# A graph transformer on one core: expert rows stored as finite numbers and signs of infinities, and added by multiply-adds

## The diff under test

The experts store rows twice as wide: the finite numbers (0 where the row is NaN or infinite) and, beside them, a value that is -1 for plus infinity, +1 for minus infinity, and 0 otherwise. The router also prepares `beyond`, -10000 where the token's weight is above 0. The second layer adds both halves to `X` by one multiply-add each. Gathers have five buffers instead of two; the scatters come after all gathers, one more of them in this block and one fewer in the next; the loops over tile pairs in this phase are unrolled.

```diff
-SENT1 = (250, 420, 780, 829, ET)
+SENT1 = (250, 420, 780, 830, ET)
...
+    def pairs(self, eng, first, end, step):
+        if self.unrolled:
+            for i in range(first, end):
+                step(i)
+        else:
+            with eng.Fori(first, end, 1) as i:
+                step(i)
...
+                v.tensor_scalar(k.beyond[:, :], k.weight[:, :], 0.0, -1.0e4, ALU.is_gt, ALU.mult)
...
-        y = ph.sb("y", [P, NT, D])
+        parts = 2 if parted else 1
+        y = ph.sb("y", [P, NT, parts * D])
...
-                        wait_past(pe, y_ok, g * NT + (m - 1))
+                        wait_past(pe, taken, g * NT + (m - 1))
...
+                def part(g, s, m, n):
+                    v, link = nc.vector, Chain(dve, chain, g * (NT * 2) + m * 2)
+                    whole, finite, side = raw[m % 2][0:n, :], y[0:n, m, 0:D], y[0:n, m, D:2 * D]
+                    v.tensor_tensor(whole, ps_y[m % 2][0:n, 0:D], sb2[s][0:n, :], ALU.add).then_inc(taken, 1)
+                    dve.wait_ge(taken, g * NT + m + 1)
+                    link(v.tensor_scalar(finite, whole, -FMAX, FMAX, ALU.max, ALU.min))
+                    v.tensor_single_scalar(over[m % 2][0:n, :], whole, FMAX, ALU.is_gt)
+                    link(v.tensor_tensor(same[m % 2][0:n, :], whole, finite, ALU.is_equal))
+                    v.scalar_tensor_tensor(out=side, in0=whole, scalar=-FMAX, in1=over[m % 2][0:n, :], op0=ALU.is_lt, op1=ALU.subtract)
+                    v.tensor_tensor(finite, finite, same[m % 2][0:n, :], ALU.mult).then_inc(y_ok, 1)
...
-        got = [ph.sb(f"got{b}", [P, D]) for b in range(2)]
-        fin, ind = ph.sb("fin", [P, D]), ph.sb("ind", [P, 3, D])
-        tok = Tokens(nc, k, ph)
+        RING1 = 5
+        got = [ph.sb(f"got{b}", [P, 2 * D]) for b in range(RING1)]
+        tok = Tokens(nc, k, ph, unrolled=True)
...
                 for t in range(NB):
-                    if t >= 2:
-                        pool.wait_ge(got_used[t % 2], t // 2)
-                    pool.indirect_dma_start(out=got[t % 2][:, :], out_offset=None, in_=k.expert_out,
-                                            in_offset=bass.IndirectOffsetOnAxis(ap=k.source[:, t:t + 1], axis=0)).then_inc(got_ok[t % 2], 16)
-                    scatter(pool, k, 1, SENT1[2] + t, SENT1[2] + t + 1)
+                    wait_past(pool, got_used, t - RING1 + 1)
+                    pool.indirect_dma_start(out=got[t % RING1][:, :], out_offset=None, in_=k.expert_out,
+                                            in_offset=bass.IndirectOffsetOnAxis(ap=k.source[:, t:t + 1], axis=0)).then_inc(got_ok[t % RING1], 16)
+                scatter(pool, k, 1, SENT1[2], SENT1[3])
...
                 def mixed(i, t, b, rows):
-                    dve.wait_ge(got_ok[b], i * 16 + 16)
-                    link = Chain(dve, adding, t * 7)
-                    x = flat(k.X[:, bass.ds(t, 1), :])
-                    link(v.tensor_scalar(got[b][:, :], got[b][:, :], k.weight[:, bass.ds(t, 1)], None, ALU.mult))
-                    link(v.tensor_scalar(fin[:, :], got[b][:, :], -FMAX, FMAX, ALU.max, ALU.min))
-                    v.tensor_tensor(ind[:, 0, :], got[b][:, :], fin[:, :], ALU.is_equal)
-                    v.tensor_tensor(ind[:, 1, :], got[b][:, :], fin[:, :], ALU.is_gt)
-                    link(v.tensor_tensor(ind[:, 2, :], got[b][:, :], fin[:, :], ALU.is_lt))
-                    link(v.tensor_tensor(fin[:, :], fin[:, :], ind[:, 0, :], ALU.mult))
-                    link(v.tensor_tensor(ind[:, 1, :], ind[:, 1, :], ind[:, 2, :], ALU.subtract))
-                    link(v.scalar_tensor_tensor(out=fin[:, :], in0=ind[:, 1, :], scalar=1.0e4, in1=fin[:, :], op0=ALU.mult, op1=ALU.add))
-                    link(v.tensor_tensor(x, x, fin[:, :], ALU.add))
-                    v.tensor_copy(ind[:, 0, 0:1], k.ones[:, 0:1]).then_inc(got_used[b], 1)
+                    dve.wait_ge(got_ok[t % RING1], (t // RING1 + 1) * 16)
+                    x, rows_in = k.X[:, t, :], got[t % RING1]
+                    v.scalar_tensor_tensor(out=x, in0=rows_in[:, 0:D], scalar=k.weight[:, t:t + 1], in1=x,
+                                           op0=ALU.mult, op1=ALU.add).then_inc(adding, 1)
+                    dve.wait_ge(adding, t + 1)
+                    v.scalar_tensor_tensor(out=x, in0=rows_in[:, D:2 * D], scalar=k.beyond[:, t:t + 1], in1=x,
+                                           op0=ALU.mult, op1=ALU.add).then_inc(got_used, 1)
+                    dve.wait_ge(got_used, t + 1)
...
-        k.expert_out = dram("expert_out", [EXPERTS * EROWS, D])
+        k.expert_out = dram("expert_out", [EXPERTS * EROWS, 2 * D])
```

More of the change, by code:

```diff
@@ L64 @@
 BIG = 1.0e30
+FMAX = 3.4028234663852886e38
 LN_EPS = 1e-05
@@ L216, with __init__ @@
 class Tokens:
-    def __init__(self, nc, k, ph, norm=True):
-        self.nc, self.k, self.norm = nc, k, norm
+    def __init__(self, nc, k, ph, norm=True, unrolled=False):
+        self.nc, self.k, self.norm, self.unrolled = nc, k, norm, unrolled
         self.xn = [ph.sb(f"xn{b}", [P, D]) for b in range(2)]
@@ L241, in __init__, with pair @@
         self.dve_going = ph.sem("dve_going")
+    def pairs(self, eng, first, end, step):
[5 more added lines that the diff above has]
+                step(i)
     def blocks(self, eng, step):
-        step(0, 0, 0, P)
-        step(0, 1, 1, P)
-        with eng.Fori(1, PAIRS, 1) as i:
+        def pair(i):
             for b in range(2):
                 step(i, i * 2 + b, b, P)
+        pair(0)
+        self.pairs(eng, 1, PAIRS, pair)
         step(PAIRS, NB - 1, 0, LAST)
@@ L260, in pair @@
             second(i, i * 2 + 1, 1, P)
-        each_pair(eng, pair)
+        pair(0)
+        self.pairs(eng, 1, PAIRS, pair)
         second(PAIRS, NB - 1, 0, LAST)
@@ L275, in skewed_by_two @@
         pair(0)
-        with eng.Fori(1, PAIRS - 1, 1) as i:
-            pair(i)
+        self.pairs(eng, 1, PAIRS - 1, pair)
         first(PAIRS, NB - 1, 0, P)
@@ L1830, in spread_rows, with feed_forward @@
     pool.wait_ge(sem, 16 * NB)
-def feed_forward(nc, k, name, rows_in, rows_out, width, experts, per_expert, func, w1, b1, w2, b2, columns=None):
+def feed_forward(nc, k, name, rows_in, rows_out, width, experts, per_expert, func, w1, b1, w2, b2, columns=None, parted=False):
     TOKS = [(m * P, min(P, width - m * P)) for m in range(-(-width // P))]
@@ L1850, in feed_forward @@
         hT = ph.sb("hT", [P, FC, width])
-        y = ph.sb("y", [P, NT, D])
+        parts = 2 if parted else 1
+        y = ph.sb("y", [P, NT, parts * D])
+        raw, same, over = ([ph.sb(f"{s}{b}", [P, D]) for b in range(2)] if parted else None for s in ("raw", "same", "over"))
+        chain = ph.sem("chain")
         ps_x = [ph.ps(f"ps_x{c}", [P, 512]) for c in range(DC)]
@@ L1857, in feed_forward @@
             ph.sem(s) for s in ("x_in", "turned", "xT_ok", "hid", "relu_ok", "y_ps", "y_ok", "y_out"))
+        taken = ph.sem("taken") if parted else y_ok
         def turn_of(eng, step, head, i):
@@ L1976, in group @@
                         dve.wait_ge(y_ps, g * NT + m + 1)
-                        nc.vector.tensor_tensor(y[0:n, m, :], ps_y[m % 2][0:n, 0:D], sb2[s][0:n, :], ALU.add).then_inc(y_ok, 1)
+                        if parted:
+                            part(g, s, m, n)
+                        else:
+                            nc.vector.tensor_tensor(y[0:n, m, :], ps_y[m % 2][0:n, 0:D], sb2[s][0:n, :], ALU.add).then_inc(y_ok, 1)
                 take(0)
@@ L1988, in graph_tables @@
     KW = 128
-    FMAX = 3.4028234663852886e38
     with Phase(nc, "l1") as ph:
@@ L2002, in graph_tables @@
         loaded, root, deg = ph.sem("loaded"), ph.sem("root"), ph.sem("deg")
-        got_ok, got_used = ([ph.sem(f"{s}{b}") for b in range(2)] for s in ("got_ok", "got_used"))
+        got_ok, got_used = [ph.sem(f"got_ok{b}") for b in range(RING1)], ph.sem("got_used")
         stored = ph.sem("stored")
@@ L2091, in graph_tables @@
         peak, diag, rden = ph.sb("peak", [P, 1]), ph.sb("diag", [P, P]), ph.sb("rden", [P, 1])
-        gram, gramT, ctxT, wqT, folded = ind[:, 0, :], ph.sb("gramT", [P, DC, KW]), ph.sb("ctxT", [P, KW]), ph.sb("wqT", [P, DC, P]), fin
+        gram, gramT, ctxT, wqT, folded = got[2][:, 0:D], ph.sb("gramT", [P, DC, KW]), ph.sb("ctxT", [P, KW]), ph.sb("wqT", [P, DC, P]), got[3][:, 0:D]
         HW = 32
@@ L2589, in gps_block_kernel @@
         k.token = sb("token", [P, NB])
-        k.weight = sb("weight", [P, NB])
+        k.weight, k.beyond = sb("weight", [P, NB]), sb("beyond", [P, NB])
         k.dinv = sb("dinv", [P, NB])
@@ L2638, in gps_block_kernel @@
                      lambda e: k.w2[bass.ds(e, 1)].rearrange("a f d -> (a f) d"),
-                     lambda e: k.b2[bass.ds(e, 1)].rearrange("a d -> (a d)"), columns=(SENT1[1], SENT1[2]))
+                     lambda e: k.b2[bass.ds(e, 1)].rearrange("a d -> (a d)"), columns=(SENT1[1], SENT1[2]), parted=True)
         k.mixw, k.mixb = sb("mixw", [P, DC, D]), sb("mixb", [1, D])
```

## What the kernel has to compute

```python
hmid = jax.nn.relu(jnp.einsum('ecd,edf->ecf', buf, w1) + b1[:, None, :])
ybuf = jnp.einsum('ecf,efd->ecd', hmid, w2) + b2[:, None, :]
y_tok = ybuf[idx, pos_g] * (prb * kept)[:, None]
y = jnp.nan_to_num(y_tok.reshape(B, L, D), nan=0.0, posinf=10000.0, neginf=-10000.0)
...
x = x + y
xn = _layernorm(x, axis=-1)      # second layer begins
```

## Baseline

| What | Value |
| --- | --- |
| Time, median of 3 runs | 6895.43 us (6891.4 to 6907.19) |
| The profiled execution: time, span | 6888.07 us, 6886.4 us |
| Busy share of the span: VectorE, GpSimd, TensorE, ScalarE | 53%, 63%, 52%, 12% |
| Experts, last bias add and last store issued | 3592.19 us, 3593.06 us |
| First gather of `graph_tables` issued, first use of it | 3597.27 us, 3600.50 us |
| Last statistics of the second layer's norm | 3828.1 us |
| Statistics of a tile: `bn_stats`, `bn_aggr` on VectorE | 427 ns, 165 ns |

### Its profile

One profiled execution on the slowest core, in us unless ns is written; L12 is line 12 of the kernel. 1 busy time (PEld: TensorE's weight loads), 2 busy tenths in 40 slices (PEclk: granted clock), 3 DMA queues, 4 the chain that ended last, 5 costly groups with the idle time before them and its releaser, 6 DMA issues. The chain is left out here.

```text
span 6886.4 us, 74725 instructions
## 1 busy us (share of the span) xinstructions
PE 3567.3 (52%) x17399; PEld 2532.3 (37%) x17399; DVE 3656.3 (53%) x9705; ACT 838.9 (12%) x2337; POOL 4367.4 (63%) x4425
## 2 busy tenths in 40 slices
PE   3355887835666666257980563333332333333365
PEld 1123643224444444145650343333332333333233
DVE  8998558997888888720118542222223222222701
ACT  0000320002222222121110320000000000000110
POOL 0476777767777777567764237777775777776122
PEclk9885989557877787558995865555555555555577
DMA  1000110004433336202220001111122111113013
GB/s 48 1 1 7 39 38 3 1 11 107 107 104 102 102 104 93 54 30 77 75 63 28 16 15 26 26 26 26 26 25 29 25 25 26 26 26 24 10 63 91
DMA packets 261520, 296.35 MB, mean 43 GB/s; under 512 B 124714, under 2 KB 194662, under 8 KB 261334
## 3 DMA queue, kind: packets, MB, share of 16 engines
q0 software_dynamic: 159136, 209.82, 14.9%
q1 hardware_dynamic: 102198, 84.30, 4.0%
HBM read 243.86 MB, written 49.95 MB: 43 GB/s over the span
## 5 line engine op out<-in xcount | busy, mean ns | idle before, releaser
L1325 POOL DMA_INDIRECT conv_got<-gcn_table,conv_slot x1760 | 1721.8, 978 | 695.4 <-issue 535.5
L509 POOL DMA_INDIRECT sorted<-row,slot x1515 | 1535.8, 1014 | 904.6 <-issue 494.2
L1352 PE MATMUL conv_ps_sum<-conv_got,conv_member 128*128 128x64 f32 x3520 | 864.1, 427 | 1457.0 <-DMA conv_got<-gcn_table,conv_slot 1457.0
L1352 PEld LDWEIGHTS conv_ps_sum<-conv_got,conv_member 128*128 128x128 f32 x3520 | 784.0, 328 | 1537.1 <-issue 1494.9
L1367 DVE TENSOR_TENSOR work<-work,conv_ps_sum 128x64 f32 x1760 | 384.2, 218 | 1654.0 <-PE conv_ps_sum L1352 1527.7
L1426 POOL DMA_INDIRECT attend_got<-hs,other x928 | 902.3, 972 | 330.5 <-issue 262.3
L1519 PE MATMUL attend_ps_sum<-attend_got,attend_memberF 128*128 128x264 f32 x1856 | 629.3, 501 | 432.9 <-DVE attend_got L1573 237.0
L1519 PEld LDWEIGHTS attend_ps_sum<-attend_got,attend_memberF 128*128 128x128 f32 x1856 | 443.2, 250 | 568.2 <-issue 274.5
L1340 ACT COPY conv_slot<-other 128x4 int32 (+1 forms) x440 | 84.2, 193 | 2211.1 <-DMA conv_got<-gcn_table,conv_slot 2133.8
L1344 DVE TENSOR_TENSOR conv_member<-ramp,local 128x512 f32<-128x512 f32 x440 | 311.8, 709 | 0.1
L1573 DVE TENSOR_TENSOR attend_got<-attend_got,attend_ps_scan 128x1024 f32<-128x1024 f32 x232 | 277.1, 1215 | 2.0
(11 more groups left out here) (523 smaller groups left out, 6193.2 us busy)
## 6 DMA issues: line engine op xcount, KB each, us to landing
conv_got<-gcn_table,conv_slot POOLq DMA_INDIRECT x1760, 2.4
sorted<-row,slot POOLq DMA_INDIRECT x1515, 2.1
experts_w<-in_L_ffn_w SPq DMA_DIRECT2D x16, 1024.0 KB
attend_got<-hs,other POOLq DMA_INDIRECT x928
X<-in_x SPq DMA_DIRECT2D x2, 6144.0 KB
expert_rows<-route_zero SPq DMA_DIRECT2D x1, 7808.0 KB, 26.3
hs<-l_rows SPq DMA_DIRECT2D x48, 132.0 KB
experts_x<-expert_rows SPq DMA_DIRECT2D x16, 384.0 KB
```

The costliest lines, as they stand in the source:

```text
L509: pool.indirect_dma_start(out=k.graph[n].slots, out_offset=bass.IndirectOffsetOnAxis(ap=k.slot[n][:, c:c + 1], axis=0), in_=k.row[n][:, c: ...
L1325: pool.indirect_dma_start(out=self.got[b][:, j, :], out_offset=None, in_=self.table, in_offset=bass.IndirectOffsetOnAxis(ap=self.slot[b][: ...
L1352: last = self.nc.tensor.matmul(ps_sum[j][:, 0:self.width], self.member[b][:, j, :], self.got[b][:, j, :], start=True, stop=True)
```

## Measured

Run time went down by 1.5%.

The changed kernel takes 6790.65 us (median of 4 runs, 6783.08 to 6796.89) against 6893.41 us before (4 runs, 6882.81 to 6907.19); the ratio is 0.9849, 95% interval 0.9829 to 0.987. The profiled executions have spans of 6788.2 and 6886.4 us.

| Stretch | before, us | after, us | difference |
| --- | --- | --- | --- |
| Experts: first turning of rows to last store issued | 461.3 | 511.0 | +49.7 |
| From there to the first multiply-add of the gathered rows | 7.4 | 9.4 | +2.0 |
| Gather and statistics, to the last aggregate | 227.7 | 78.2 | -149.5 |
| Normalising sweep, to the last maximum of the keys | 67.1 | 59.0 | -8.1 |
| To the first product of the convolutions | 158.0 | 158.8 | +0.8 |

The account below looks back on a forecast made before the run. VectorE was taken as the bound, busy 202 of the 228 us in which expert rows return. From 6895 us, 148 saved there, 4 added in the experts and 3 saved by unrolling gave 6748 us, eight times in ten 6724 to 6782 us.

Parts of the forecast that it names:

- the sum: Whole kernel: 6895 - 148 + 4 - 3 = 6748 us.
- The gather stretch: Return of expert rows in the second layer: 1.6 us per tile, 78 us, with VectorE still leading by little.
- 0.485 us: Finish stage's multiply-add of the same form, taken as the time of each new one reading the gathered row.
- 3 us were forecast: Normalising stretch behind the gathers: unrolled loops may save 3 us.
- the 102 us that the forecast put them under: Normalising stretch: 50 scatters at 1.38 us, 69 us in all, fit under its 102 us.
- the term for the experts: Experts: added VectorE work has room, only the last tile shows, with a store twice as large, +4 us.
- 2 us for the first landing: Start of the gathering: 2 us more until the first gathered rows land.
- VectorE's 2.5 us per tile: Experts: taking the halves apart is six VectorE operations per tile, some 2.5 us.
- TensorE's 3.04 us of products: Experts: a tile's eight products at 0.380 us are 3.04 us, with TensorE back to back.
- The strongest way to the other side: Experts: doubled stores and longer VectorE chain delay TensorE 10 us in each of 16 groups, 160 us, near 6910 us; slower 0.02.

## Looking back

### Why the prediction was right in the main part and wrong in the sum

The main cause of the measured outcome, 6893.41 us to 6790.65 us, is that VectorE does less for each tile while the experts' rows come back, with gathers that keep up with it: that stretch fell from 227.7 us to 78.2 us. The second cause takes a third of it back: the experts ahead of it grew from 461.3 us to 511.0 us, since TensorE waits there for its next rows.

The gather stretch was forecast at 78 us and took 78.2 us. The reasoning held point by point, and the number is not luck, since its terms were measured too. VectorE set the pace before (busy for 202 of 228 us, while the gathers waited 105 us for it) and sets it after (the multiply-adds waited 3 us for gathers in all). The two multiply-adds took 0.455 and 0.486 us, where 0.485 us had been read from the finish stage. Twice the bytes per gather were harmless: with half of them the stretch took 77.5 us. What the forecast did not divide, the runs did: with the loops alone unrolled in the kernel before, the stretch took 206.4 us; with all of the change but two buffers instead of five, 113.7 us. In this order the unrolled loop is worth 21 us, the fewer operations 93 us and the buffers 35.5 us. Moving the scatters behind the gathers is part of the 93 us and a condition of the rest: by the times of the kernel before, a gather and a scatter in turn hold GpSimd for 2.58 us, about 126 us for 49 tiles (an estimate). The forecast moved them but gave the move no part in the gain, and no run isolates it.

The normalising sweep behind it gained 8 us by the unrolling, where 3 us were forecast. The edge sort's 50 scatters, moved behind the gathers, did fit under that sweep: the last was issued at 3785.49 us and the sweep ended at 3789 us. The margin was narrow: the 102 us that the forecast put them under reached beyond the sweep, which alone was 67 us before and 59 us after; the scatters took 64 us and began 7 us ahead of it.

The step that failed is the term for the experts: "Only the last tile shows, with a store twice as large: +4 us." The experts grew by 49.7 us. (2.0 us more passed from there to the first multiply-add, where the forecast had set 2 us for the first landing.) The forecast compared VectorE's 2.5 us per tile with TensorE's 3.04 us of products and saw TensorE idle for 0.0 us ahead of those products. The 3.04 us was misread: a tile has sixteen products, not eight, and they overlap, so that a tile takes 3.45 us, against 2.2 us of VectorE. That error cost nothing; VectorE has room within a group. But both readings were of the wrong row. TensorE's wait stood at another operation, the turning of the next group's rows, which needs a load. That load is issued by SyncE behind the finished group's store and, in seven of the groups, behind the next expert's weights. The store waits for VectorE's last operation. So the added operations (store issued 2.4 us instead of 0.5 us behind the products, in one such group) and the store's doubled bytes (row load issued 10.4 us instead of 8.0 us behind the store, average of the seven) lie on TensorE's path after all, once per group with weights. The trace of before showed it: in that group the row load was issued 5.5 us before TensorE used the rows (5.4 us after the change, when it waited for them), and TensorE had 5.4 us of short waits at that place already, in five groups, so there was no slack to take.

The run that isolates it changes only the order: with the rows asked for ahead of the store, and all of VectorE's work and the bytes kept, the experts took 456.8 us, TensorE's waits behind the first fell from 37 us to nothing, and the kernel took 0.9772 of the time of the kernel before on its chip. With the wide store alone the experts took 489.3 us, with the VectorE operations alone 489.0 us: both halves count, about alike, and together (506.3 us on the same chip) less than their sum.

The waits cost more than their own length. Of the 49.7 us, 31.9 us are idle time and 16.8 us are the same TensorE instructions running slower; 1 us stays unaccounted for. Around one wait of 5.53 us the mean granted clock read 0.75 and then 0.81, where it had been 1.00; the levels behind such means are 1.2 and 2.4 GHz, and in the run without waits it was 0.99 over the whole stretch. The Trainium skill's page "TensorE: Matmul & The Clock Gate", section "HAM oscillation — how this bites in real kernels", describes matmul bursts that start at the lower clock behind each wait for a DMA; the trace agrees: right behind the wait of 5.53 us eight turnings took 1.89 us and the 64 products after them 15.54 us, where the same group before the change took 1.06 and 14.00 us.

On the order of transfers, the Trainium skill's page "DMA: Bandwidth & Descriptors", section "Queues, rings and completion order", says that descriptors of one issuing engine's ring are taken in ring order on each DMA engine. No run here tests that: what grew was the time until the row load was issued, while from its issue to TensorE's use of the rows passed 5.5 us before and 5.4 us after. Whether another issuing engine would have helped was not tried.

The strongest way to the other side was named by its right mechanism, TensorE held back by the doubled store and the longer chain, but priced at 10 us in each of 16 groups. It was about 3.1 us per group on average (49.7 us over 16), mostly in the seven with weights. So it could not turn the sign, but it deserved a place in the sum and not in the tail.

### What to carry to other kernels

When work is moved under a busy engine, compare it not only with that engine's busy row: follow everything that waits for the moved work, here the store and what stands behind it in the same issuing order, to the next load that the busy engine needs, and read the slack there. Issue the load for the next group ahead of the store of the last one, since the load's buffer is free long before the store's data is ready; here that one order was worth about 50 us. A pipeline of small gathers wants enough buffers for landing plus use, and this shows only after the work per tile has become short: here VectorE waited 1.9 us for gathers in all before the change, with two buffers, and 32.6 us with two buffers after it.

### What the runs showed of the hardware that had not been expected

- A row gather of 2 KB per row took GpSimd 0.956 us to issue, one of 1 KB 0.983 us before the change and 0.955 us (median) in the changed kernel with half the row stored and gathered: the issue did not grow with the bytes, and 163 GB/s went by while VectorE still set the pace.
- Issuing the load of a bias spread over all partitions held SyncE for 3.5 to 5.4 us behind the stores of the kernel before and for 5.1 to 6.4 us behind those of the changed kernel. That the store's size sets this is not shown: with the wide store it was 4.2 to 6.0 us in the same experts on another chip, and 3.8 to 5.6 us with the rows asked for earlier. What holds it was not isolated.
- The loop over tile pairs cost about 0.43 us per tile of the gather stretch (21 us over 49 tiles) with the same VectorE operations. About 8 us of these were operations that took longer in the loop (202.27 us of busy time against 194.44 us unrolled), the rest idle time. Which part of the loop costs this was not isolated.
- The kernel before took 6893.41 us beside the changed one and 6991.19 us on another chip, on which four of the altered kernels ran. From the first product of the convolutions to the first gather of the finish, the changed kernel took 2765.4 us, and the one with its rows asked for earlier 2864.2 us on that other chip; why is open.
